# Expert-row additions ahead of the scan's last products, and expert-row loads in GpSimd's queue

### What is the reference?

```python
# recurrence: one state of 8x8 for each batch and head, 512 steps
def step(S, inp):
    r_, w_, k_, v_, kk_, b_ = inp
    sab = jnp.einsum('bhvk,bhk->bhv', S, kk_)
    S = S * jnp.exp(w_)[:, :, None, :] + sab[..., None] * b_[:, :, None, :] + v_[..., None] * k_[:, :, None, :]
    y = jnp.einsum('bhvk,bhk->bhv', S, r_)
    return (S, y)
...
yn = (y - mu) / jnp.sqrt(var + 0.00064) * ln_w.reshape(H, N) + ln_b.reshape(H, N)
out = (yn + bonus).reshape(B, T, C) * g
return out @ output.T
...
# 48 experts, each on its own 128 tokens
out = jnp.zeros_like(xf).at[idx.reshape(-1)].add(y.reshape(-1, D))
...
s = _L0_attn_ref(xn, ...)
g = _silu(_L0_ffn_ref(xn, ...))
x = x + s * g
xn = _layernorm(x, axis=-1)
```

### Which lines change?

The last lot's three additions of expert rows are issued earlier in GpSimd's program: the first ahead of the products of lot 14, the second between them, the third ahead of the products of lot 15. In the closing the eight loads of expert rows leave SyncE's program, where they stood between the loads of batches 3 and 4, and are issued by GpSimd once the four loads of batch 1 have landed.

```diff
--- before.py
+++ after.py
@@ -614,15 +614,14 @@
                 add(n, 2)
                 if n:
                     output(n - 1, 1)
+            add(LOTS - 1, 0)
             output(LOTS - 2, 0)
+            add(LOTS - 1, 1)
             output(LOTS - 2, 1)
-            add(LOTS - 1, 0)
-
+            add(LOTS - 1, 2)
             output(LOTS - 1, 0, LOW)
             output(LOTS - 1, 1, LOW)
-            add(LOTS - 1, 1)
             output(LOTS - 1, 0, HIGH)
-            add(LOTS - 1, 2)
             g.wait_ge(X["added"][EL - 1], 16 * (LOTS // TURN))
 
         @block.tensor
@@ -907,13 +906,17 @@
 
             for b in range(HALF):
                 rwkv(b)
-            for b in range(B):
-                sp.dma_start(acc[:, b], Av[b]).then_inc(rows[b], 16)
             for b in range(HALF, B):
                 rwkv(b)
             for dst, src in loads:
                 sp.dma_start(dst, src).then_inc(fetched, 16)
             sp.wait_ge(fetched, 16 * len(loads))
+
+        @block.gpsimd
+        def _(g):
+            g.wait_ge(loaded[1], 64)
+            for b in range(B):
+                g.dma_start(acc[:, b], Av[b]).then_inc(rows[b], 16)
 
         @block.tensor
         def _(pe):
```

### Where does the old version spend its time?

How to read it: one execution, slowest core, us unless ns; L and a number is a source line. 1 busy time by engine, 2 the same in 40 slices (tenths; PEclk the granted TensorE clock), 3 DMA queues, 4 the chain that set the end, 5 groups by cost and what they waited for, 6 DMA issues and landing times. The chain is left out here.

```text
span 2952.1 us, 37048 instructions
## 1 busy us (share of the span) xinstructions
PE 2364.0 (80%) x10189; PEld 1042.1 (35%) x10280; DVE 2165.6 (73%) x5970; ACT 1707.3 (58%) x3093; POOL 1013.5 (34%) x979
## 2 busy tenths in 40 slices
PE   6666378775778999769999989868778888768887
PEld 2211267663343434333333333323331111233443
DVE  6999589995686665456666656577479999567777
ACT  4444344442556666462222278655579999677775
POOL 0222489892244554240000044300020000048886
PEclk8777566676889999889999989988989999889999
DMA  3112575625165765431111033200031111011110
GB/s 130 57 57 71 141 133 103 111 33 145 57 218 108 143 117 113 93 140 50 34 35 36 24 81 89 60 0 1 16 102 44 44 44 45 16 41 32 37 40 25
DMA packets 301388, 211.65 MB, mean 72 GB/s; under 512 B 157640, under 2 KB 266104, under 8 KB 300536
## 3 DMA queue, kind: packets, MB, share of 16 engines
q1 hardware_dynamic: 263216, 191.81, 24.4%
q0 software_dynamic: 19712, 14.96, 3.7%
q10 hardware_dynamic: 18256, 2.52, 0.5%
HBM read 136.18 MB, written 62.52 MB: 67 GB/s over the span
## 5 line engine op out<-in xcount | busy, mean ns | idle before, releaser
L3219 ACT ACTIVATE ca_pw<-ca_ps,ca_mx 128x512 f32<-128x512 f32 x512 | 342.8, 932 | 9.9 <-DVE ca_mx L3255 9.9
L3255 DVE TENSOR_REDUCE ca_mx<-ca_ps 128x1 f32<-128x512 f32 x512 | 311.1, 673 | 1.8 <-PE ca_ps L3185 1.8
L3051 DVE CUSTOM_DVE_ANT_0 mx_sums<-mx_ps,w_w2f 128x384 f32<-128x384 f32 (+3 forms) x512 | 218.2, 486 | 112.3 <-PE mx_ps L3006 110.9
L2994 PE MATMUL gm_ps<-gm_h,w_w2f 128*128 128x512 f32 x512 | 239.0, 607 | 3.1 <-DVE gm_h L3079 3.1
L3219 ACT ACTIVATION_READ_ACCUMULATOR ca_pw<-ca_ps,ca_mx 128x1 f32 x512 | 231.2, 452 | 0.0
L3185 PE MATMUL ca_ps<-qs,ks 128*128 128x512 bf16 x482 | 167.3, 396 | 53.7 <-ACT ca_pw L3219 35.7
L2693 ACT ACTIVATE ta_pw<-ta_ps,w_cst 128x1280 f32<-128x1280 f32 x128 | 168.0, 1322 | 35.5 <-PE ta_ps L2573 35.4
L2419 ACT ACTIVATE at_pw<-at_ps 128x1280 f32<-128x1280 f32 x128 | 154.8, 1236 | 30.9 <-PE at_ps L2384 30.9
L3123 ACT ACTIVATE gm_h<-gm_ps,w_w2f 128x512 f32<-128x512 f32 x64 | 44.0, 687 | 218.4 <-PE gm_ps L2994 218.4
L2825 DVE TENSOR_TENSOR ta_pw<-ta_pw,w_cst 128x384 f32<-128x384 f32 x128 | 70.7, 552 | 132.4 <-ACT ta_pw L2693 129.3
L2738 POOL DMA_INDIRECT Acc<-XN,f_idx x64 | 104.1, 1626 | 154.5 <-DVE XN L2796 139.9
(11 more groups left out here) (578 smaller groups left out, 6215.3 us busy)
## 6 DMA issues: line engine op xcount, KB each, us to landing
Pd<-s_p SPq DMA_DIRECT2D x48, 384.0 KB, 4.0
ex_w<-e_w SPq DMA_DIRECT2D x48, 256.0 KB
Qd<-rp_q SPq DMA_DIRECT2D x4, 2048.0 KB, 9.6
ss_ellb<-Rd SPq DMA_DIRECT2D x32, 256.0 KB, 3.3
qs<-Pd SPq DMA_DIRECT2D x32, 192.0 KB
ks<-Pd SPq DMA_DIRECT2D x32, 192.0 KB
Pd<-cs_p SPq DMA_DIRECT2D x16, 384.0 KB, 2.4
GX<-Qd SPq DMA_DIRECT2D x44, 128.0 KB
```

Of the source, the lines that this page charges most:

```text
L2994: last = pe.matmul(at, W(("h1", "h2")[layer])[:, j * 512 + f * 128:j * 512 + (f + 1) * 128], (h0, h1)[layer][:, j, :], start=(j == 0), sto ...
L3051: return v.tensor_tensor_reduce(out=sums[:, bank, at:at + n], in0=ps[:, bank, at:at + n], in1=K["w2f"]("down")[:, T - n:T], scale=-1.0, sc ...
L3219: act.activation(pw[:, h % BUF, jk, :], ps[:, (h * NB + jk) % BANKS, :], ACT.Exp, bias=mx[:, h % H, jk:jk + 1], accum_out=z[:, h % H, jk:j ...
L3255: v.tensor_reduce(mx[:, h % H, jk:jk + 1], ps[:, q % BANKS, :], AX.X, ALU.max, negate=True).then_inc(S["top"], 1)
```

### How fast was the old version?

| what | us |
|---|---|
| kernel before, median of 3 runs | 2949.73 |
| lowest and highest of them | 2948.99, 2950.78 |
| the profiled execution, its own time | 2953.79 |
| its span in the trace | 2952.1 |
| VectorE's first idle in the closing, until the loads of batch 0 | 21.1 |
| first load of the closing issued | 701.67 |
| VectorE's `finished(0)` starts | 727.42 |
| an addition of expert rows, issue to landing, median at the scan's end | 3.4 |
| a load of expert rows, issue to landing, median | 6.1 |

### What was expected?

Bound at the scan's end by VectorE's last states, GpSimd's last product, TensorE's sums and the last store of y, in the closing by the loads. 2949.7 - 1.3 (loads) - 0 (additions) = 2948.4 us; range 2944.5 to 2951.5.

### Did it help?

Change in run time: -0.23%.

| | kernel before | changed kernel |
|---|---|---|
| median of 20 runs each, us | 2951.24 (2947.07 to 2959.29) | 2945.19 (2940.37 to 2950.81) |
| ratio, 95% interval | | 0.9977 (0.9970 to 0.9984) |
| own time of the profiled execution, its span | 2953.79, 2952.1 | 2943.20, 2941.5 |
| last store of y issued | 691.15 | 691.53 |
| first load of the closing issued | 701.67 | 698.86 |

The changed kernel is faster by 6.05 us (2951.24 - 2945.19), by the interval 4.7 to 8.9 us. The two profiled executions differ by more, 10.6 us, since the one of before was slower than its median and the one of after faster than its own.

What follows compares the result with a forecast made beforehand.

Steps and rivals of the forecast that it cites:

- The additions do not set the end: Scan's end: the last addition's rows land near 692.3 us, the store of y, issued at 691.15, must land too; gain 0.
- Freed time ahead of the last product brings nothing, with a possible loss of 1 us: Scan's end: GpSimd's last product starts right behind ScalarE's copy of the states; counted 0, additions ahead may cost 1 us.
- 2.9 us gained: Closing: with expert rows in another queue, batch 4 comes earlier and VectorE may start 2.9 us sooner.
- a slip of batch 3: Closing: rows sharing the transfer rate with batches 2 and 3 delay batch 3 by 1.3 to 2.6 us, estimate 1.6.
- its own slowest case: Closing and scan's end: rows take half the rate, batch 3 slips 5.2 us, later last product adds 1 us: 2953.0 us.

### Why was the prediction wrong?

The main cause of the measured outcome is the end of the scan's phase: GpSimd's drain, 5.6 us long, came off the path. GpSimd ends a phase with a drain (DRAIN in the trace), and only then steps into the barrier that ends the phase. Before, its last wait was for the last addition's landing at 692.24 us, and the drain behind it ended at 698.03, 3.4 us after the last store of y had landed (694.59). With the additions early, it ended at 694.39, ahead of the store at 694.97, and the closing's first load came 7.33 us behind the issue of that store instead of 10.52. With the last additions issued early and the loads left in SyncE's queue the kernel took 0.9987 of before (0.9978 to 0.9996), with the loads alone moved 1.0000 (0.9991 to 1.0009).

- **"The additions do not set the end" was the step that failed.** It compared two landings, near 692.3 for the last addition and later for the store, and both were read rightly (692.24 and 694.59). But a phase ends when the last engine reaches the barrier, and GpSimd does that only after its drain. The 10.5 us between the last store's issue and the first load stood in the trace before, and the prediction didn't account for them. Putting the third addition alone back behind the last product gave a gap of 10.19 us again; the changed kernel with 4.0 us of plain products added on GpSimd, and no transfer moved, gave 10.47.
- **Freed time ahead of the last product brings nothing, with a possible loss of 1 us.** The prediction put the room that the early additions leave ahead of GpSimd's last product at 0. The product indeed starts no earlier (352.7 us after the scan's opening barrier in both) and nothing was lost. But the store is issued 0.4 us sooner by that count (357.5 instead of 357.9), because TensorE's last sixteen products took 2.05 us instead of 2.47. They ran at a granted clock of 1.00 (2.4 GHz), where before it had fallen to 0.50 (1.2 GHz) from 689.5 us on; ahead of them TensorE had idled 0.83 us instead of 2.61. The same stretch, 690 to 691 us, before and then after (PE, PEld, DVE, ACT, POOL, granted clock, DMA share, GB/s):

```profile
690.00:691.00 1.00, 0.49 (x3) 0.19 (x1) 0.00 (x0) 0.48 (x2) 0.42 (x1) 0.50 0.00 0
```

```profile
690.00:691.00 1.00, 0.86 (x8) 0.67 (x6) 0.00 (x0) 0.10 (x1) 0.00 (x0) 1.00 0.00 0
```

  The difference held in every trace: 2.46 to 2.47 us behind 2.6 us of idle time in the three kernels with the scan's old order, 2.05 us behind 0.8 us (1.85 in one) in all five traces with at least two of the three additions early, the one with the third put back among them.
- **The loads: 2.9 us gained, 1.6 us lost to a slip of batch 3, 1.3 us left.** This was the forecast's only gain: with the expert rows out of SyncE's queue, batch 4 should come early enough for VectorE to finish batch 0 sooner. The slip was over-sized, 0.25 us (14.22 to 14.47 us behind the first load). The gain was over-sized more: it took for granted that batch 4 would be there when batch 0's inverse root was. It came 24.31 us behind the first load and still held VectorE up for 1.7 us; with the loads left in SyncE's queue and only the additions moved it came after 24.33 us. In the kernel before it had come after 25.34 us, with only the loads moved after 25.84. The same bytes lie ahead of batch 4 in either order (the rows and five batches, 2048 + 5 x 895.5 KB; in the changed kernel the last rows landed at 722.92 and batch 4 was there at 723.17), and the transfers are limited by rate (331 GB/s before, 347 after while batch 3 was on its way), which the prediction itself had read from the trace and then didn't carry through to batch 4. Nothing of the term shows: with only the loads moved the ratio was 1.0000, with an interval of 2.7 us to either side, which alone would not exclude 1.3 us. The Trainium skill, "DMA: Bandwidth & Descriptors", section "Issuing engines are not separate DMA queues", says that transfers issued by different engines end up on the same 16 DMA engines and interleave, and that issuing from several saves only the sequencer's time of issue. By that the trace agrees: 8.5 us of SyncE's issuing were taken away, and batch 4 came at the same time, 24.31 us against 24.33.
- **The sum.** Forecast were 1.3 us, measured 6.05 (4.7 to 8.9), and 5.1 by the medians when both were run again (ratio 0.9981, 0.9972 to 0.9990, which is 3.0 to 8.3 us). In the traces the scan's phase, from barrier to barrier, is 364.8 us before and 361.2 after, and 361.2 with the additions alone moved: 3.6 us, of which 3.2 are the drain and 0.4 TensorE's products. The closing adds 0.4 (82.4 to 82.0 us), within a scatter of 80.2 to 82.7. Argued from the traces the change is worth some 4 us. That lies inside the second interval and just outside the first; the rest, about 1 to 2 us by the medians, wasn't found. The unchanged stages behind the closing scatter over 7 us from trace to trace, and their lengths don't follow the change. In the repeat of the changed kernel the scan itself ran 5.3 us longer in the trace, so one trace's phase scatters too; the gap between last store and first load, 7.33 us again, does not.
- **The range and the chances.** The measured 2945.19 us lies in the range of 2944.5 to 2951.5, but by luck: the largest gain that the prediction's terms allow is 2.9 us, or 2946.8. Nor did the upper end cover its own slowest case, 2953.0. The chance of 0.92 went to "within 0.2%" and 0.05 to "faster by over 0.2%". The first measurement, 0.23% faster, lies just beyond that, the second, 0.19%, just within; the direction was right, for a reason that the runs don't bear out, and the size too small by a factor of four to five.

### What carries over to other kernels?

The end of a phase is where the last engine steps into the barrier, not where the last transfer lands: account for the whole gap between the last visible work and the first work of the next phase, and look at the sequencers' own instructions there. In a phase in which GpSimd issues indirect transfers, let it finish early: its last wait or work should end about the drain's length (5.6 us with 96 indirect transfers, 7.6 with 128) ahead of the other engines' end. Moving loads to another queue brought nothing that these runs could show, while the transfers were limited by rate; fewer bytes ahead of the awaited ones should help, but no run here tested that.

### What did the runs show of the hardware?

- GpSimd's drain at the end of a phase took 5.61 to 5.64 us in seven traces (96 indirect transfers in the phase), 4.96 with 60, and 7.56 to 7.57 at the end of the attention's phase with 128. That length counts from the end of GpSimd's last work or wait, even where its last transfer had landed 7.9 us before that end. In phases with no transfer of GpSimd's it was over 0.07 us behind the last work.
- Where the drain ended last (five traces), SyncE's first load came 3.64 to 3.66 us behind it; where the store landed last (three traces), 3.89 us behind the landing. In between lie the barriers and the clearing of six groups of semaphores, in all eight traces.
- In the closing, with eight plain loads of 256 KB issued by GpSimd, its drain was over 8.8 to 10.3 us behind the last issue; nothing waited for it there.
